# Attention scores, bias and value products on TensorE in a new order: column-tiled score chunks between two value products, bias by transposes

## The chip, the core and the metric

One core of a Trainium2 chip runs the whole program. The metric is device time in microseconds (us), lower is better. TensorE (PE, with its weight loads shown as PEld) multiplies, VectorE (DVE) and ScalarE (ACT) work beside it, GpSimd (POOL) and SyncE (SP) mostly issue DMAs. All of them run from hand-written instruction lists and meet only in semaphores.

## The reference, cut to what matters

A block of a transformer: a modulated layer norm, attention with a shared bias, then a second modulated layer norm and a mixture of experts with a shared expert. The change touches the attention alone. Shapes: 2 sequences of 1024 tokens, 128 channels, 16 heads of 8 channels.

```python
pre = jax.nn.silu(x @ Wpre + bpre)
logits = jnp.einsum('bnc,bmc->bnm', pre, pre) / jnp.sqrt(jnp.float32(c))
score = jnp.einsum('bhnd,bhmd->bhnm', q, k) / jnp.sqrt(jnp.float32(dh))
final_logits = pi[0] * logits[:, None, :, :] + score
attn = jax.nn.softmax(final_logits, axis=-1)
out = jnp.einsum('bhnm,bhmd->bhnd', attn, v)
```

The `logits` are the same for all heads of a sequence. They are symmetric, as both factors are `pre`.

## The kernel before, in words

The attention runs in 8 blocks of 256 queries (`BLOCKS`, four for each sequence), each over 16 heads. Every head's scores are computed twice.

The first time serves the row maximum. A score chunk (`pe_score_chunk`, line 369) is one bf16 matmul of 128 queries by 512 keys; four chunks make a head: two query tiles by two key halves. They go in turn to two PSUM banks. DVE adds the bias logits from SBUF and reduces to a row maximum (`dve_max_chunk`, line 378), and chunk c may be written when DVE is done with chunk c-2 (`ttr_done`). This work runs 11 heads ahead (`LEAD`), so in heads 0 to 4 of a block it belongs to heads 11 to 15 of the same block, and from head 5 on to the next block. After eight heads DVE makes three small operations of the maxima (`dve_max_parts`), TensorE turns them (`pe_max_rows`, line 405), ScalarE copies them (line 414), and SP sends them by DMA into rows of `qd` (lines 422, 424).

The second time, keys stand on the partitions: eight matmuls of 128 keys by 256 queries for a head (line 486), four in each of two steps, into a four-bank area `s2p`. At these the maximum is already subtracted, since `qd` holds it as extra rows. In head 0 of a block each of the eight is preceded by an f32 matmul of `preT` by `pre_blk` (line 484), which puts the bias below it; the later heads add the difference of two heads' scores to what stands in PSUM (the operands hold this head's and the previous one's parts). ScalarE takes the exponential of each step's four tiles (line 544) into `work`.

The value products (`pe_values`, line 449) come one group of four heads later: each is four f32 matmuls with a stationary operand of 9 columns, one for each of the four 32-column parts of the array, for one key tile m. There are eight in a group, one in each step. Each f32 matmul is two instructions.

So a step of `pe_block` is: a chunk, four recomputed scores, a chunk, a value product. TensorE's instructions run in the order written; waits in between are for `ttr_done`, `exp_done` (the exponential two steps back) and, at a group's first product, `av_evac`. In heads 4 and 6 TensorE also turns the last block's outputs (`pe_norm`, line 457) for DVE's `dve_norm` (lines 561, 564). In heads 10 and 11 it computes the bias logits of the block after the next (`pe_logits`, line 348), in f32 from `pre_blk`, and ScalarE copies them to `logits` (line 355). `pre_blk` is a scaled copy of 256 columns of `preT`: for the first two blocks ScalarE makes it (line 1459), for the others POOL (line 1250).

In head 0 to 3 of block 0 there are no value products, and the last group's come after the loop (64 instructions at the end). In block 7 there are no chunks from head 5 on.

Of the kernel before, what the change touches and what calls it, by code (L numbers as in the profile page):

```python
# [10 lines left out]
ALU = mybir.AluOpType  # L11
# [3 lines left out]
P = 128  # L15
C = 128
HEADS = 16
# [50 lines left out]
def build(nc, x, wq, wk, wv, wproj, bproj, wpre, bpre, pi, cond, wmod,  # L68
          router_w, gate_up_w, down_w, shared_gate_w, shared_up_w, shared_down_w, out):
    with ExitStack() as ctx:  # L70
# [24 lines left out]
        pre_blk = sb("pre_blk", [P, 2, QB])  # L95
# [217 lines left out]
        pre_first = sem("pre_first")  # L313
# [3 lines left out]
        pre_loaded = [sem(f"pre_loaded{b}") for b in range(BATCH)]  # L317
# [17 lines left out]
        def pe_logits(pe, blk, j, bank=MISC):  # L335
# [15 lines left out]
        def act_logits(act, blk, j, bank=MISC):  # L351
            t, b, i = blk
            nt, half = j // 2, j % 2
            act.wait_ge(l_done, t * 4 + (j + 1))
# [105 lines left out]
        def pe_block(pe, blk, first=False, last=False):  # L460
            t, b, i = blk
            for h in range(HEADS):
                g = h // GH
                for st in range(2):
# [24 lines left out]
                    if ahead is blk or not last:  # L489
                        pe_score_chunk(pe, ahead, ah, 2 * st + 1)  # L490
                    if not (first and g == 0):

                        if step % 8 == 0:
# [5 lines left out]
                        mm = pe_values(pe, b if g else before(blk)[1], (g - 1) % GROUPS, step % 8)  # L499
                        if step % 8 == 7:  # L500
# [679 lines left out]
        def _(pool):  # L1180
# [66 lines left out]
            for t in range(BLOCKS - 2):  # L1247
                _, b, i = block_at(t + 2)
                pool.wait_ge(s2_done, t * STEPS + 2)
                pool.tensor_scalar(pre_blk[:, t % 2, :], preT[:, b, i * QB:(i + 1) * QB], small[:, 4:5], None,  # L1250
# [348 lines left out]
```

## Time and profile before

| what | us |
|---|---|
| median of 3 runs | 686.09 |
| lowest and highest | 686.05, 689.24 |
| the profiled execution | 685.19 |
| its span | 683.4 |
| TensorE busy | 612.0 |
| VectorE busy | 449.5 |
| ScalarE busy | 369.4 |

The profile is of one execution. Its span runs from the first instruction to the last and is 1.8 us shorter than that execution's own time. A timeline row gives the start, the time from the first start to the last end of its instructions, the engine, the line, the operands and how many instructions were merged; in brackets stands the idle time of the engine before it and what ended it. A matmul is pipelined and its end is modelled, so neighbouring rows overlap: the distance between starts is the cost in a stream. The blocks of attention last from about 93 to 535 us; ahead of them lie the projections, behind them the experts.

### The profile page before, as it was taken

The page shows a single profiled execution, that of the slowest core. Times are in us where ns is not written, and L with a number is a line of the kernel's source. Part 1 is how long each engine was busy: PE and PEld are TensorE (multiplying, and loading weights), DVE is VectorE, ACT ScalarE, POOL GpSimd, SP SyncE. Part 2 cuts the span into 40 slices and gives each one's busy share as a digit, 9 for nine tenths or more (in the row PEclk, how much of TensorE's full clock was granted, in tenths as well). Part 3 has the DMA queues.
Part 4 walks back from the last instruction along what each step waited for, and adds up shares of the span by engine and source line. Part 5 has one row for each costly group of instructions (what it writes and reads, how often), then busy time and mean ns, then how long its engine had stood idle before and what let it go on. Part 6 is the DMA issues. An engine that isn't in the chain of part 4 may idle for free.

```text
span 683.4 us, 11700 instructions
## 1 busy us (share of the span) xinstructions
PE 612.0 (90%) x4489; PEld 292.2 (43%) x4489; DVE 449.5 (66%) x1343; ACT 369.4 (54%) x443; POOL 104.1 (15%) x114
## 2 busy tenths in 40 slices
PE   1699879999999999999999999999999858898980
PEld 1335334444444444444444444444443436346840
DVE  5757529778877867877887786788770386622323
ACT  1446447666665665666566566566578323223420
POOL 8105771100100100000000400000000000450035
PEclk9999989999999999999999999999999985999996
DMA  3151200510421241010010420101007400022323
GB/s 104 23 152 63 78 12 2 89 38 5 61 37 36 39 57 37 2 35 21 17 35 1 115 76 5 37 1 36 25 1 237 133 0 1 24 70 63 107 70 100
DMA packets 44830, 34.93 MB, mean 51 GB/s; under 512 B 4680, under 2 KB 41416, under 8 KB 44680
## 3 DMA queue, kind: packets, MB, share of 16 engines
q1 hardware_dynamic: 36216, 21.77, 11.8%
q0 software_dynamic: 2768, 9.61, 6.5%
q10 hardware_dynamic: 5792, 2.82, 1.5%
q8 instruction: 36, 0.59, 0.4%
q14 instruction: 18, 0.15, 0.1%
HBM read 23.05 MB, written 10.49 MB: 49 GB/s over the span
## 4 chain that ended last, share of the span: by engine, by line
PE 80%; DVE 9%; DMA 3%; ACT 3%; issue 2%; POOL 2%; SPq 0%; POOLq 0%; ACTq 0%; DVEq 0%
PE psum L449 20%; PE psum L369 19%; PE psum L486 16%; PE psum L348 5%; PE psum L484 4%; PE psum L1296 3%; DVE junk L378 3%; PE psum L800 2%; POOL kd L714 2%; PE psum L727 1%; PE psum L457 1%; PE psum L729 1%; PE psum L735 1%; PE psum L1275 1%; DVE work L1525 1%
## 5 line engine op out<-in xcount | busy, mean ns | idle before, releaser
L378 DVE CUSTOM_DVE_ANT_0 junk<-psum,logits 128x512 bf16<-128x512 f32 x512 | 339.6, 690 | 105.6 <-PE psum L369 105.4
L544 ACT ACTIVATE work<-psum 128x1024 f32<-128x1024 f32 x256 | 262.0, 1024 | 129.9 <-PE psum L486 127.2
L369 PE MATMUL psum<-kd,qz 128*128 128x512 bf16 x512 | 194.1, 384 | 3.7 <-DVE row_max L378 1.6
L486 PE MATMUL psum<-qd,kd 128*128 128x256 bf16 x1024 | 162.3, 273 | 0.0
L449 PE MATMUL psum<-work,v_aug 128*9 128x256 f32 x2048 | 157.3, 381 | 0.8 <-ACT av_sb L533 0.8
L486 PEld LDWEIGHTS psum<-qd,kd 128*128 128x128 bf16 x1024 | 98.9, 98 | 49.7 <-issue 15.7
L369 PEld LDWEIGHTS psum<-kd,qz 128*128 128x128 bf16 x512 | 49.6, 97 | 105.7 <-DVE row_max L378 81.9
L449 PEld LDWEIGHTS psum<-work,v_aug 128*9 128x9 f32 x2048 | 31.2, 88 | 78.4 <-issue 75.4
L378 DVE DVE_READ_ACCUMULATOR2_ANT row_max<- 128x1 f32 x512 | 42.2, 82 | 0.0
L348 PE MATMUL psum<-preT,pre_blk 128*128 128x512 f32 x64 | 36.9, 666 | 5.3 <-ACT pre_blk L1459 3.2
L484 PE MATMUL psum<-pre_blk,preT 128*128 128x256 f32 x128 | 37.9, 398 | 3.7 <-DMA qd<-cT 3.7
L1250 POOL TENSOR_SCALAR pre_blk<-preT,small 128x256 f32<-128x256 f32 x6 | 5.5, 921 | 214.1 <-PE psum L486 214.0
L355 ACT ACTIVATE logits<-psum 128x512 f32<-128x512 f32 x32 | 19.1, 597 | 24.6 <-PE psum L348 24.6
L766 DVE TENSOR_TENSOR work<-psum,work 128x512 f32<-128x512 f32 x16 | 11.0, 691 | 24.8 <-PE psum L729 24.8
L484 PEld LDWEIGHTS psum<-pre_blk,preT 128*128 128x128 f32 x128 | 21.5, 200 | 10.9 <-DMA qd<-cT 4.2
L752 ACT ACTIVATE work<-psum 128x512 f32<-128x512 f32 x16 | 9.6, 597 | 28.7 <-PE psum L727 28.7
L1296 PE MATMUL psum<-work,kd 128*128 128x512 bf16 x96 | 23.1, 379 | 0.7 <-ACT logits L355 0.7
L714 POOL DMA_INDIRECT kd<-expert_outputs,pos x16 | 15.5, 971 | 52.8 <-DMA expert_outputs<-kd 48.2
L694 POOL MEMSET work<- 128x128 f32 x1 | 0.2, 204 | 150.8 <-PE psum L449 150.8
L709 POOL DMA_INDIRECT sorted_tokens<-kd,pos x16 | 15.6, 975 | 49.2 <-DVE pos L1094 44.6
L1444 ACT ACTIVATE kd<-psum,crow 128x1024 bf16<-128x1024 f32 x14 | 15.6, 1113 | 13.8 <-PE psum L1296 13.8
L727 PE MATMUL psum<-work,preT 128*128 128x512 f32 x32 | 18.7, 670 | 1.0 <-ACT kd L835 1.0
(184 smaller groups left out, 488.0 us busy)
## 6 DMA issues: line engine op xcount, KB each, us to landing
qd<-q_parts SPq DMA_DIRECT2D x24, 96.0 KB
sorted_tokens<-zero_rows POOLq DMA_DIRECT2D x8, 256.0 KB, 4.2
kd<-L_ffn_gate_up_proj SPq DMA_DIRECT2D x1, 2048.0 KB, 11.9
kd<-sorted_tokens SPq DMA_DIRECT2D x8, 256.0 KB, 2.8
expert_outputs<-kd ACTq DMA_DIRECT2D x8, 256.0 KB, 2.3
qd<-q_parts SPq DMA_DIRECT2D x24, 64.0 KB
k_parts<-work POOLq DMA_DIRECT2D x6, 256.0 KB, 2.6
kd<-k_parts POOLq DMA_DIRECT2D x6, 256.0 KB, 10.9
```

Of the source, the lines that this page charges most:

```text
L348: pe.matmul(psum[:, bank, :], pre_blk[:, t % 2, nt * P:(nt + 1) * P], preT[:, b, half * CH:(half + 1) * CH], start=True, stop=True).then_i ...
L355: act.activation(logits[:, t % 2, nt, half * CH:(half + 1) * CH], psum[:, bank, :], ACT.Copy).then_inc(l_evac, 1)
L369: pe.matmul(psum[:, S1B + c % 2, :], qz[:, h, nt * P:(nt + 1) * P], kd[:, b, h, half * CH:(half + 1) * CH], start=True, stop=True).then_in ...
L378: dve.tensor_tensor_reduce(out=junk[:, c % 2, :], in0=psum[:, S1B + c % 2, :], in1=logits[:, t % 2, nt, half * CH:(half + 1) * CH], scale= ...
L449: mm = pe.matmul(avp[32 * j:32 * j + DH + 1, g % 2, :], v_aug[:, vb, m, g * GH + j, :], probs[:, g % 2, j, m, :], start=(m == 0), stop=(m ...
L484: pe.matmul(s2p[:, m, :], preT[:, b, keys], pre_blk[:, t % 2, :], start=(m % 2 == 0), stop=True, skip_group_check=True)
L486: mm = pe.matmul(s2p[:, m, :], kd[:, b, h, keys], qd[:, h, :], start=False, stop=True, skip_group_check=True)
L544: act.activation(probs[:, g % 2, h % GH, 4 * st:4 * st + 4, :], s2p[:, 4 * st:4 * st + 4, :], ACT.Exp).then_inc(exp_done, 1)
L709: pool.indirect_dma_start(out=sorted_dram, out_offset=bass.IndirectOffsetOnAxis(ap=pos[:, t:t + 1], axis=0), in_=rows[:, t, :], in_offset= ...
L714: pool.indirect_dma_start(out=got[:, t, :], out_offset=None, in_=expert_dram, in_offset=bass.IndirectOffsetOnAxis(ap=pos[:, t:t + 1], axis ...
L727: pe.matmul(psum[:, BANK_G[u], :], w_gT[:, k * P:(k + 1) * P], cols, start=True, stop=True).then_inc(gate_ps, 1)
L1296: mm = pe.matmul(psum[:, bank + half, :], select[:, part, h, :], parts[0][1][:, part, half * CH:(half + 1) * CH], start=(part == 0), stop= ...
```

## The change

It does four things.

1. In heads with value products the two products of a head stand together at the end of its second step. The third and fourth chunk move there too, one ahead of each product.
2. These two chunks (`pe_score_chunk_tiled`) are each written as four matmuls with a stationary operand of 32 queries, whose outputs go to the four 32-partition parts of the same bank. One semaphore count stands behind the last. Heads without value products keep the old order.
3. In head 0 of a block the eight f32 products of line 484 are replaced by 16 f32 transposes of the already computed `logits` (`pe_turned_logits`), four ahead of each two recomputed scores. They add nothing new, as `logits` holds the bias of this block in SBUF for DVE.
4. `pre_blk`, its copies on ScalarE and POOL and their semaphores go. `pe_logits` reads `preT`, and the scale is applied where ScalarE copies the logits out. On POOL the key loads now wait for `c_loaded` alone, and the zeroing DMAs of `sorted_tokens` follow right behind them.

```diff
@@ pe_logits @@
             if j == 0:
-                if t < 2:
-                    pe.wait_ge(pre_first, t + 1)
-                else:
-                    pe.wait_ge(pre_loaded[t % 2], t // 2)
+                pe.wait_ge(pre_out[b], 2)
...
-            pe.matmul(psum[:, bank, :], pre_blk[:, t % 2, nt * P:(nt + 1) * P],
+            at = i * QB + nt * P
+            pe.matmul(psum[:, bank, :], preT[:, b, at:at + P],
                       preT[:, b, half * CH:(half + 1) * CH], start=True, stop=True).then_inc(l_done, 1)
+
+        def pe_turned_logits(pe, blk, m0):
+
+            t, b, i = blk
+            if m0 == 0:
+                pe.wait_ge(l_evac, t * 4 + 4)
+            for n in range(4):
+                m, nt = m0 + n // 2, n % 2
+                pe.matmul(s2p[:, m, nt * P:(nt + 1) * P], logits[:, t % 2, nt, m * P:(m + 1) * P], ident[:, :],
+                          is_transpose=True, start=(n == 0), stop=True, skip_group_check=True)
@@ act_logits @@
             act.activation(logits[:, t % 2, nt, half * CH:(half + 1) * CH], psum[:, bank, :],
-                           ACT.Copy).then_inc(l_evac, 1)
+                           ACT.Copy, scale=small[:, 4:5]).then_inc(l_evac, 1)
...
+        def pe_score_chunk_tiled(pe, blk, h, c):
+
+            t, b, i = blk
+            nt, half = c // 2, c % 2
+            pe.wait_ge(ttr_done, t * CHUNKS + (h * 4 + c - 1))
+            for j in range(4):
+                at = nt * P + 32 * j
+                mm = pe.matmul(psum[32 * j:32 * j + 32, S1B + c % 2, :], qz[:, h, at:at + 32],
+                               kd[:, b, h, half * CH:(half + 1) * CH], start=True, stop=True)
+            mm.then_inc(s1_done, 1)
@@ pe_block @@
-                    if ahead is blk or not last:
+                    more = ahead is blk or not last
+                    values = not (first and g == 0)
+                    if more and (st == 0 or not values):
                         pe_score_chunk(pe, ahead, ah, 2 * st)
...
-                        if h == 0:
-                            pe.matmul(s2p[:, m, :], preT[:, b, keys], pre_blk[:, t % 2, :],
-                                      start=(m % 2 == 0), stop=True, skip_group_check=True)
+                        if h == 0 and m % 2 == 0:
+                            pe_turned_logits(pe, blk, m)
...
-                    if ahead is blk or not last:
-                        pe_score_chunk(pe, ahead, ah, 2 * st + 1)
-                    if not (first and g == 0):
+                    if more and st == 0:
+                        pe_score_chunk(pe, ahead, ah, 1)
+                    elif more and not values:
+                        pe_score_chunk(pe, ahead, ah, 3)
+                    if values and st == 1:
...
-                        mm = pe_values(pe, b if g else before(blk)[1], (g - 1) % GROUPS, step % 8)
+                        for m in range(2 * (h % GH), 2 * (h % GH) + 2):
+                            if more:
+                                pe_score_chunk_tiled(pe, ahead, ah, 2 + m % 2)
+                            mm = pe_values(pe, b if g else before(blk)[1], (g - 1) % GROUPS, m)
@@ scalar @@
-            act.wait_ge(pi_scaled, 1)
-            act.wait_ge(pre_out[0], 2)
-            for t in range(2):
-                act.activation(pre_blk[:, t, :], preT[:, 0, t * QB:(t + 1) * QB], ACT.Copy,
-                               scale=small[:, 4:5]).then_inc(pre_first, 1)
```

On TensorE, this stood before at the last step of head 15 of a block and the start of the next block's head 0 (line 369 a chunk, 486 recomputed scores, 449 a value product, 484 a bias product, which is two instructions in the trace):

```order
L369 MATMUL psum<-kd,qz 128x512
L486 MATMUL psum<-qd,kd 128x256 x4
L369 MATMUL psum<-kd,qz 128x512
L449 MATMUL psum<-work,v_aug 9x256 x4
L369 MATMUL psum<-kd,qz 128x512
L484 MATMUL psum<-pre_blk,preT 128x256
L486 MATMUL psum<-qd,kd 128x256
```

Its first four rows are one step, and each step of the heads ahead of it reads the same. Now the whole of head 15 and the start of the next head 0 stand on TensorE like this (376 a whole chunk, 386 a tiled one, 503 recomputed scores, 467 a value product, 353 a transpose of bias logits):

```order
L376 MATMUL psum<-kd,qz 128x512
L503 MATMUL psum<-qd,kd 128x256 x4
L376 MATMUL psum<-kd,qz 128x512
L503 MATMUL psum<-qd,kd 128x256 x4
L386 MATMUL psum<-kd,qz 32x512 x4
L467 MATMUL psum<-work,v_aug 9x256 x4
L386 MATMUL psum<-kd,qz 32x512 x4
L467 MATMUL psum<-work,v_aug 9x256 x4
L376 MATMUL psum<-kd,qz 128x512
L353 MATMUL psum<-ident,logits 128x128 x4
L503 MATMUL psum<-qd,kd 128x256 x2
```

The products went from the end of each step to the end of the head, two chunks moved between them in another form, and a bias product with one score became four transposes with two scores.

On TensorE in head 14, the transposes of the row maxima (line 405) stood behind a value product before:

```order
L369 MATMUL psum<-kd,qz 128x512
L449 MATMUL psum<-work,v_aug 9x256 x4
L405 MATMUL psum<-ident_b,c_parts 16x128 x2
L369 MATMUL psum<-kd,qz 128x512
L486 MATMUL psum<-qd,kd 128x256 x4
```

Now (line 423) they stand between a whole chunk and recomputed scores:

```order
L376 MATMUL psum<-kd,qz 128x512
L503 MATMUL psum<-qd,kd 128x256 x4
L376 MATMUL psum<-kd,qz 128x512
L423 MATMUL psum<-ident_b,c_parts 16x128 x2
L503 MATMUL psum<-qd,kd 128x256 x4
L386 MATMUL psum<-kd,qz 32x512 x4
```

They kept their place after the first step, but the value product that stood in that step has moved away from them.

## Rows read from the trace of the kernel before

**Rows 1.** The page: busy time of each engine, share of the span, instructions.

```profile
PE 612.0 (90%) x4489; PEld 292.2 (43%) x4489; DVE 449.5 (66%) x1343; ACT 369.4 (54%) x443; POOL 104.1 (15%) x114
```

**Rows 2.** Busy by window: length, PE, PEld, DVE, ACT, POOL, clock, DMA, GB/s.

```profile
264.00:321.00 57.00, 56.99 (x484) 25.22 (x476) 44.44 (x137) 36.48 (x42) 0.92 (x1) 1.00 0.08 22
```

**Rows 3.** Timeline of PE, one step: start, us, engine, line, operands, count.

```profile
272.43 0.39 PE L369 MATMUL psum<-kd,qz 128*128 128x512 bf16 x1
272.65 0.60 PE L486 MATMUL psum<-qd,kd 128*128 128x256 bf16 x4
273.09 0.38 PE L369 MATMUL psum<-kd,qz 128*128 128x512 bf16 x1
273.40 0.62 PE L449 MATMUL psum<-work,v_aug 128*9 128x256 f32 x8
273.95 0.39 PE L369 MATMUL psum<-kd,qz 128*128 128x512 bf16 x1
```

**Rows 4.** Timeline of all engines at 273.48 to 273.50, inside a value product.

```profile
273.40 0.12 PEld L449 LDWEIGHTS psum<-work,v_aug 128*9 128x9 f32 x8 [0.32 <-issue]
273.40 0.40 PE L449 MATMUL psum<-work,v_aug 128*9 128x256 f32 x4
```

**Rows 5.** Timeline, eight value products without anything between, behind the loop.

```profile
539.47 3.64 PE L449 MATMUL psum<-work,v_aug 128*9 128x256 f32 x64
```

**Rows 6.** Timeline of PE, a value product with row-maximum transposes behind it, head 14.

```profile
259.17 0.62 PE L449 MATMUL psum<-work,v_aug 128*9 128x256 f32 x8
259.61 0.28 PE L405 MATMUL psum<-ident_b,c_parts 128*16 128x128 bf16 x2
259.81 0.39 PE L369 MATMUL psum<-kd,qz 128*128 128x512 bf16 x1
```

**Rows 7.** Timeline of PE, head 0 of a block, bias products; then the next block's.

```profile
264.61 0.59 PE L484 MATMUL psum<-pre_blk,preT 128*128 128x256 f32 x2
265.04 0.27 PE L486 MATMUL psum<-qd,kd 128*128 128x256 bf16 x1
265.15 0.60 PE L484 MATMUL psum<-pre_blk,preT 128*128 128x256 f32 x2
...
321.94 0.59 PE L484 MATMUL psum<-pre_blk,preT 128*128 128x256 f32 x2
```

**Rows 8.** Timeline of PE, f32 transposes of 128 by 128: four, then eight.

```profile
283.09 0.66 PE L457 MATMUL psum<-ident,av_sb 128*128 128x128 f32 x4
283.59 0.38 PE L369 MATMUL psum<-kd,qz 128*128 128x512 bf16 x1
...
534.62 1.09 PE L614 MATMUL psum<-ident,kd 128*128 128x128 f32 x8
```

**Rows 9.** Timeline of DVE: a plain chunk, then those around head 4's extra work.

```profile
272.86 0.69 DVE L378 CUSTOM_DVE_ANT_0 junk<-psum,logits 128x512 bf16<-128x512 f32 x1 [0.17 <-PE psum L369]
...
283.27 0.08 DVE L378 DVE_READ_ACCUMULATOR2_ANT row_max<- 128x1 f32 x1
...
283.94 0.25 DVE L561 RECIPROCAL recip<-psum 128x16 f32<-128x16 f32 x1
...
284.43 0.68 DVE L378 CUSTOM_DVE_ANT_0 junk<-psum,logits 128x512 bf16<-128x512 f32 x1
...
285.04 0.68 DVE L378 CUSTOM_DVE_ANT_0 junk<-psum,logits 128x512 bf16<-128x512 f32 x1
```

**Rows 10.** Timeline of ACT, exponentials of block 7: one, then six in a row.

```profile
526.16 1.03 ACT L544 ACTIVATE work<-psum 128x1024 f32<-128x1024 f32 x1
527.62 6.49 ACT L544 ACTIVATE work<-psum 128x1024 f32<-128x1024 f32 x6 [0.43 <-PE psum L486]
```

**Rows 11.** Timeline ahead of the blocks: the first logits.

```profile
30.96 1.26 ACT L1431 ACTIVATE preT<-psum,small 128x512 f32<-128x512 f32 x2
...
33.71 3.64 PE L348 MATMUL psum<-preT,pre_blk 128*128 128x512 f32 x4 [3.19 <-ACT pre_blk L1459]
```

**Rows 12.** Line 484 from 200 to 540 us: idle time before it, times.

```profile
  DMA qd<-cT: 0.2, 1
```

More of the change, by code:

```diff
@@ L94, in build @@
         preT = sb("preT", [P, BATCH, SEQ])
-        pre_blk = sb("pre_blk", [P, 2, QB])
         logits = sb("logits", [P, 2, 2, SEQ])
@@ L312, in build @@
         k_negated = sem("k_negated")
-        pre_first = sem("pre_first")
         q_stored = [sem(f"q_stored{b}") for b in range(BATCH)]
@@ L316, in build @@
         minus_k_loaded = sem("minus_k_loaded")
-        pre_loaded = [sem(f"pre_loaded{b}") for b in range(BATCH)]
         qz_first = sem("qz_first")
@@ L353, in act_logits @@
             nt, half = j // 2, j % 2
+            if t == 0 and j == 0:
+                act.wait_ge(pi_scaled, 1)
             act.wait_ge(l_done, t * 4 + (j + 1))
             act.activation(logits[:, t % 2, nt, half * CH:(half + 1) * CH], psum[:, bank, :],
-                           ACT.Copy).then_inc(l_evac, 1)
+                           ACT.Copy, scale=small[:, 4:5]).then_inc(l_evac, 1)
         def pe_score_chunk(pe, blk, h, c):
@@ L488, in pe_block @@
                     mm.then_inc(s2_done, 1)
-                    if ahead is blk or not last:
-                        pe_score_chunk(pe, ahead, ah, 2 * st + 1)
-                    if not (first and g == 0):
-                        if step % 8 == 0:
+                    if more and st == 0:
[3 more added lines that the diff above has]
+                    if values and st == 1:
+                        if h % GH == 0:
                             pe.wait_ge(exp_done, t * STEPS + 8 * g)
@@ L498, in pe_block @@
                                 pe.wait_ge(av_evac, t * GROUPS + (g - 1))
-                        mm = pe_values(pe, b if g else before(blk)[1], (g - 1) % GROUPS, step % 8)
-                        if step % 8 == 7:
+                        for m in range(2 * (h % GH), 2 * (h % GH) + 2):
+                            if more:
+                                pe_score_chunk_tiled(pe, ahead, ah, 2 + m % 2)
+                            mm = pe_values(pe, b if g else before(blk)[1], (g - 1) % GROUPS, m)
+                        if h % GH == GH - 1:
                             mm.then_inc(av_done, 1)
@@ L1246, in _ @@
             pool.wait_ge(kd1_filled, 3)
[L1247 to L1250, printed above, removed]
-                                   ALU.mult).then_inc(pre_loaded[t % 2], 1)
-                if t == 0:
-                    pool.wait_ge(k_stored, 96)
-                if t < BPB - 1:
-                    pool.wait_ge(c_loaded[1], (t + 1) * 64)
-                    for slot in range(2 * t, 2 * t + 2):
-                        part = K_PART[slot]
-                        pool.dma_start(kd[slot * DH:(slot + 1) * DH, 1, :, :],
-                                       k_dram[0, part * DH:(part + 1) * DH, :, :]).then_inc(k_loaded, 16)
-                        pool.dma_start(kd[PREV + slot * DH:PREV + (slot + 1) * DH, 1, 1:, :],
-                                       k_dram[1, part * DH:(part + 1) * DH, 0:HEADS - 1, :]).then_inc(minus_k_loaded, 16)
+            pool.wait_ge(k_stored, 96)
+            for t in range(BPB - 1):
+                pool.wait_ge(c_loaded[1], (t + 1) * 64)
+                for slot in range(2 * t, 2 * t + 2):
+                    part = K_PART[slot]
+                    pool.dma_start(kd[slot * DH:(slot + 1) * DH, 1, :, :],
+                                   k_dram[0, part * DH:(part + 1) * DH, :, :]).then_inc(k_loaded, 16)
+                    pool.dma_start(kd[PREV + slot * DH:PREV + (slot + 1) * DH, 1, 1:, :],
+                                   k_dram[1, part * DH:(part + 1) * DH, 0:HEADS - 1, :]).then_inc(minus_k_loaded, 16)
             ffn_pool(pool)
```

## The prediction

> **What bounds the kernel now.** I read the page first. TensorE is busy for 612.0 us, 90% of the span, with VectorE at 449.5 and ScalarE at 369.4 [rows 1]. A share over the whole span can mix stages, so the busy time by windows comes next: inside the blocks TensorE fills 56.99 us of 57.00 at a granted clock of 1.00, the 2.4 GHz level, while VectorE has 44.44 and ScalarE 36.48 [rows 2]. So in the blocks every ns on TensorE's path is a ns of the end, as long as the others keep their slack. Ahead and behind of the blocks the change moves little.
>
> Busy is not the same as streaming, though. In the timeline of one step [rows 3] a chunk followed by recomputed scores takes 0.22 (272.43 to 272.65), the four scores 0.44, but a chunk followed by a value product 0.31 and the value product followed by a chunk 0.55. A step is 1.52 and a head 3.04.
>
> **Part 1, what a value product costs beside its streaming.** Sixty-four of its instructions in a row, eight products, take 3.64 from first start to last end [rows 5]; one alone spans 0.62 [rows 3]. So a further product costs (3.64 - 0.62) / 7 = 0.43. In a step it costs 0.55, so leaving it costs 0.12; entering it costs 0.31 - 0.22 = 0.09. Together 0.21 for each stretch of value products. What is it paid for? Not for the change between bf16 and f32: in head 0 a bf16 score is followed by an f32 product after 0.11 (265.04 to 265.15), without a gap [rows 7]. And the row-maximum transposes, which are bf16 but use 16 columns of the array, start 0.44 behind a value product, and the 0.20 up to the next chunk is paid behind them [rows 6]. So it is paid where the array goes between the whole form and the form of 32 columns, whatever the data. The new chunks have the second form. A head then pays 0.21 once instead of twice.
>
> How many heads? Block 0 has 12 with products, blocks 1 to 6 have 96, block 7 has 5 that have chunks too: 113. 113 x 0.21 = 23.7 us off.
>
> **Part 2, the tiled chunk.** No row shows one. Nearest is the value product. It is two passes of four instructions, one for each part of the array; the first four span 0.40 [rows 4], all eight 0.62 [rows 3], so a pass costs 0.22. A stream in it moves 256 columns of 4 bytes. A whole chunk, one stream of 512 columns of 2 bytes, as many bytes, costs 0.22 too [rows 3], so the four streams of a pass run at once and not one after another. A stream of a tiled chunk moves those same 512 columns of 2 bytes: I expect four at once in 0.22, no dearer than the whole chunk. Lower bound of its extra: nothing. Upper bound inside my forecast: 0.03 for each of 226, 7 us. I take zero, as rows 5 show that these parts stream without gaps.
>
> The weight loads are the point to doubt. All eight loads of a value product are done within 0.12 of its start, while its first four matmuls run for 0.40 [rows 4]: the second pass's weights were loaded under the first pass's matmuls, in the same columns and rows. The Trainium skill (TensorE: Matmul & The Clock Gate, What overlaps and what doesn't) says that a load overlaps running matmuls only if it goes to another row group; column tiles share all rows, so by that rule the loads of each tiled chunk would lie open. This trace shows the opposite for f32 with 9 columns; for bf16 with 32 no row here does. That case is a rival below, priced from the row.
>
> **Part 3, the bias.** Before: eight products of 0.43 (264.61 to 265.04) in a block [rows 7]. After: for each two of them (0.86) four f32 transposes. Four such transposes cost 0.50 up to the next chunk (283.09 to 283.59); eight span 1.09 and four 0.66, so four more cost 0.43 [rows 8]. Ends: 0.43 and 0.66, the latter if each four were alone with their whole drain. Even that is below 0.86, so a loss is excluded. I take 0.50, the row with another matmul behind it: 0.36 off for each of 4 x 8 = 32 pairs, 11.5 us (6.4 to 13.8).
>
> **Part 4, what comes in place.** *VectorE.* Chunks in a row cost it 0.61 each (284.43 to 285.04) [rows 9], 2.44 a head. The new head, counted from its first chunk: second chunk 0.66, scores 0.88, third chunk 1.41, product 1.63, fourth chunk 2.06, product 2.28, end 2.83. VectorE starts 0.43 after a chunk's matmul (272.43 to 272.86) and its bank is free some 0.70 later. First chunk: free at 1.13, wanted at 1.41. Second: 1.79, wanted at 2.06. Third: 2.54, wanted at 2.83. So 0.27 to 0.29 is to spare at each: no wait in a plain head. But VectorE ends the fourth chunk 0.27 into the next head. The maximum parts behind it take 0.67 (283.27 to 283.94) and the norm 0.49 (to 284.43) [rows 9]. After head 12 it takes up the next first chunk at 0.94 instead of 0.43, frees the bank at 1.64, and TensorE, wanting it at 1.41, waits 0.2 to 0.3 with the second half of the head queued behind. After head 4 both come, and TensorE's own four transposes (0.50) give half of it back: 0.3 too. Head 6: nothing. So 0.55 a block, seven blocks: 4 us lost (0 to 8).
>
> *Row maxima in head 14.* Behind a value product they cost 0.20 and the product's own leaving of 0.12 falls away [rows 6]. Between whole matmuls they bring an entering and a leaving of their own: 0.21 in seven blocks, 1.5 lost.
>
> *Their way to the next block* (ScalarE's copy, four DMAs on SP's queue) ends two heads later; those two heads get 0.42 shorter, less the 0.21 just named. TensorE waited for it once, 0.2 us [rows 12], so how much is to spare isn't seen: 0 to 0.3 a block; I take 0.7 in all (0 to 2).
>
> *ScalarE* has two exponentials of 1.03 [rows 10] in a head of 2.83 and copies the products once a group; it stays behind TensorE. The scale in the logits' copy lies there too.
>
> *Block 7, heads 5 to 15.* Here exponentials follow each other every (6.49 - 1.03) / 5 = 1.09, of which 1.03 is work [rows 10]. ScalarE is the next bound at once: 0.06 x 2 x 11 = 1.3 at most instead of 2.3. I take 0.8 (0 to 2.3).
>
> *Ahead of the blocks.* The first logits waited for ScalarE's copies until 33.71, 3.19 of idle TensorE; `preT` was ready at 30.96 + 1.26 = 32.22 [rows 11]. 1.3 off (0 to 1.5).
>
> *POOL.* Six small copies go from an engine that was idle. The zeroing DMAs move to block 2 or 3; they could delay the maxima's DMAs once, inside the 2 us above.
>
> **Sum.** 23.7 + 11.5 + 0.8 + 1.3 - 4 - 1.5 - 0.7 = 31.1 off the profiled execution's 685.19: 654.1. The median lies 0.9 above that execution, so 655.0. With all ends at the good side: 23.7 + 13.8 + 2.3 + 1.5 - 1.5 = 39.8, so 646. At the bad side: 23.7 + 6.4 - 7 - 8 - 1.5 - 2 = 11.6, so 674; not all fall together, and the forecast's own range is 646 to 669.
>
> **Rivals.**
>
> *The loads lie open.* If each tiled chunk waits for its four loads, some 0.10 (four of the 0.12 in rows 4), 226 x 0.10 = 23 us come back: 678. For it: another data type, and 32 columns instead of 9. Against it: rows 4. This is what the skill's rule would give; the trace speaks against it. 9%.
>
> *VectorE's slack is gone.* If a chunk's way through VectorE is 0.4 longer than reckoned (a wait inside the tiled stretch keeps the next loads from being drawn forward), TensorE waits 0.1 in each of 113 heads: 11 us, 666. The 0.27 worked out from rows 9 stands against it. 12%.
>
> *The switch is not saved.* If what costs 0.21 is the change between two kinds of operand after all, a head pays it twice as before, between chunk and product: 23.7 fall away, 679. Rows 6 and 7 speak against it. 5%.
>
> *Slower: the four parts of a tiled chunk run one after another.* Then it takes 4 x 0.22 = 0.88 instead of 0.22, 226 x 0.66 = 149 us more: 804. It decides from 31.1 / 226 = 0.14 of extra for a chunk, 0.36 in all. For it: no row has bf16 streams of one and the same operand side by side. Against it: four streams of as many bytes run at once in rows 4. The skill (the same page, Measured speedup vs the span model) has three column tiles of 512 columns at 2.38 times; by its span model, one matmul and 4 ns for each further tile, the extra would be 0.012, an estimate of 2.7 us in all. 4%.
>
> **How the numbers follow.** The forecast has 70%, the rivals 30%. The likeliest time is 655. To leave out no more than 2 in 10, the range reaches from 645 to 672: it takes in the forecast and the second rival, and leaves out the first, third and fourth (18%). A change of 0.5%, 3.4 us, is about what can be told from none. Everything but the last rival is faster by more: faster 0.94, same 0.02 (several bad ends at once), slower 0.04.
>
> **What would show it.** Right: a plain head of 2.83 on TensorE; a tiled chunk followed by a product after 0.22, the product by a tiled chunk after 0.43; only the last product of a head with 0.55; VectorE's idle time small but TensorE's waits for it confined to the heads behind 4 and 12; four transposes in 0.5. Wrong: the tiled chunk's matmuls starting 0.2 apart, weight loads of line 386 starting only when the product ends, TensorE waiting for `row_max` in every head, or the transposes' stretch longer than 0.66. The forecast falls if the block's period doesn't come down from 57.3 (from 264.61 to 321.94 [rows 7]) to 53 or 54.

## The result, and the profile after

| what | before | changed |
|---|---|---|
| median, us | 687.66 (4 runs) | 653.52 (4 runs) |
| lowest and highest | 686.05, 689.88 | 646.48, 657.64 |
| ratio, 95% interval | | 0.9427 [0.9352, 0.9501] |
| profiled execution, span | 685.19, 683.4 | 657.64, 655.9 |

The ratio leaves out the two runs of the changed kernel that lie more than 1.5% above its fastest, the profiled one among them, so it lies below the quotient of the medians; two further series of the same kernel gave 0.9524 and 0.9538, and their profiles show the same stalls (below). The forecast was 655.0 in 645 to 672.

The page's busy times and its line for the instruction queue; these answer to [rows 1], where TensorE had 612.0 us in 4489 matmuls:

```profile
PE 572.9 (87%) x5167; PEld 305.8 (47%) x5167; DVE 450.3 (69%) x1343; ACT 362.5 (55%) x441; POOL 98.4 (15%) x108
...
q8 instruction: 41, 0.67, 0.4%
```

TensorE does 678 matmuls more in 39 us less. That line of the queues stood at 36 packets before; it comes back below.

A plain head on TensorE (start, us, engine, line, tiles, count), to be held against the step in [rows 3]; then a wait for VectorE, the row maxima of head 14, and the starts of two blocks:

```profile
267.58 0.39 PE L376 MATMUL psum<-kd,qz 128*128 128x512 bf16 x1
267.81 0.60 PE L503 MATMUL psum<-qd,kd 128*128 128x256 bf16 x4
268.24 0.38 PE L376 MATMUL psum<-kd,qz 128*128 128x512 bf16 x1
268.46 0.60 PE L503 MATMUL psum<-qd,kd 128*128 128x256 bf16 x4
268.99 0.40 PE L386 MATMUL psum<-kd,qz 128*32 128x512 bf16 x4
269.21 0.61 PE L467 MATMUL psum<-work,v_aug 128*9 128x256 f32 x8
269.65 0.39 PE L386 MATMUL psum<-kd,qz 128*32 128x512 bf16 x4
269.86 0.61 PE L467 MATMUL psum<-work,v_aug 128*9 128x256 f32 x8
270.40 0.39 PE L376 MATMUL psum<-kd,qz 128*128 128x512 bf16 x1
...
305.54 0.40 PE L386 MATMUL psum<-kd,qz 128*32 128x512 bf16 x4 [0.24 <-DVE row_max L396]
...
307.62 0.38 PE L376 MATMUL psum<-kd,qz 128*128 128x512 bf16 x1
307.93 0.28 PE L423 MATMUL psum<-ident_b,c_parts 128*16 128x128 bf16 x2
308.14 0.39 PE L503 MATMUL psum<-qd,kd 128*128 128x256 bf16 x2
...
313.13 0.60 PE L353 MATMUL psum<-ident,logits 128*128 128x128 f32 x4
313.57 0.38 PE L503 MATMUL psum<-qd,kd 128*128 128x256 bf16 x2
...
365.85 0.38 PE L353 MATMUL psum<-ident,logits 128*128 128x128 f32 x2
```

Read distances between starts. The head is 270.40 - 267.58 = 2.82, where it was 3.04. A tiled chunk takes 0.22 to its product (268.99 to 269.21), the first product 0.44 to the next tiled chunk; only the entry (0.53 for scores that take 0.44 elsewhere) and the exit (0.54) pay. Four transposes take 0.44 (313.13 to 313.57). The block is 365.85 - 313.13 = 52.72, down from 57.33 [rows 7].

One row of the timeline with weight loads shows how the tiled chunk is fed, against [rows 4]:

```profile
268.99 0.10 PEld L386 LDWEIGHTS psum<-kd,qz 128*32 128x32 bf16 x4 [0.21 <-DVE row_max L396]
...
269.00 0.32 PEld L467 LDWEIGHTS psum<-work,v_aug 128*9 128x9 f32 x8
```

All four loads are over in 0.10, and the product's eight follow from 269.00 on, while the chunk's matmuls still run until 269.39. The Trainium skill (TensorE: Matmul & The Clock Gate, What overlaps and what doesn't) lets a load overlap running matmuls only where its row group is another. The tiles here share all rows, and the chunk costs 0.22 all the same: the measurement decides, and no load lies open.

So far the forecast. The waits of TensorE in the blocks (line, what was waited for: total, times, longest) show something that it does not have:

```profile
PE psum L386 <- issue: 4.3, 1, 4.3
PE psum L353 <- DMA qd<-cT: 3.7, 1, 3.7
PE psum L386 <- DVE row_max L396: 3.5, 14, 0.3
...
PE psum L503 <- issue: 2.3, 1, 2.3
```

The third is forecast: two waits of 0.25 in each of seven blocks. The second stands ahead of block 0 and was there before. The first and the last have no releaser at all: TensorE stands still in block 2 and in block 0, and nothing that the profile shows holds it:

```profile
137.41 0.27 PE L503 MATMUL psum<-qd,kd 128*128 128x256 bf16 x1 [2.30 <-issue]
...
244.97 0.61 PE L386 MATMUL psum<-kd,qz 128*32 128x512 bf16 x2 [4.34 <-issue]
244.98 1.46 PE L467 MATMUL psum<-work,v_aug 128*9 128x256 f32 x8
```

The second falls between the four matmuls of one chunk (x2 of 4), where no semaphore is waited for; and the product behind it takes 1.46 instead of 0.61, as the granted clock has fallen to its lower level: it is 1.00 from 240.63 to 244.93 and 0.50 from 244.94 to 248.34. Block 2 lasts 59.11 instead of 52.72.

The windows show the stage behind the blocks, which the change does not touch (length, busy PE, PEld, DVE, ACT, POOL, then clock, DMA share, GB/s). Before:

```profile
534.62:683.40 148.78, 109.10 (x517) 67.81 (x513) 68.06 (x175) 37.46 (x63) 32.26 (x38) 0.88 0.19 58
```

And of the changed kernel, half a microsecond shorter:

```profile
507.75:655.90 148.15, 108.75 (x513) 67.72 (x513) 68.10 (x175) 36.81 (x62) 32.25 (x38) 0.88 0.20 60
```

From the starts of blocks 0 and 7 and the end of block 7: blocks 0 to 6 went from 396.38 (93.75 to 490.13) to 373.67 (93.83 to 467.50), block 7 from 44.49 to 40.25, the rest by 0.6: 22.7 + 4.2 + 0.6 = 27.5 of span in this profile.

### The profile page after: what moved, and what is told of

Read it like the earlier page. It is cut to its first block, busy times and chain, and to the rows that moved or that the text cites. A ratio compares the mean times of both kernels' runs of the same rounds, so it can differ in the third digit from the quotient of the medians.

```text
span 655.9 us, 13054 instructions
## 1 busy us (share of the span) xinstructions
PE 572.9 (87%) x5167; PEld 305.8 (47%) x5167; DVE 450.3 (69%) x1343; ACT 362.5 (55%) x441; POOL 98.4 (15%) x108
## 3 DMA queue, kind: packets, MB, share of 16 engines
q10 hardware_dynamic: 5792, 2.82, 1.5%
## 4 chain that ended last, share of the span: by engine, by line
PE 68%; DVE 15%; issue 5%; DMA 5%; ACT 3%; POOL 2%; SPq 1%; POOLq 0%; ACTq 0%; DVEq 0%
PE psum L467 13%; PE psum L503 13%; PE psum L386 9%; PE psum L376 9%; DVE junk L396 6%; PE psum L343 5%; PE psum L1312 3%; PE psum L822 2%; PE psum L353 2%; DMA kd<-L_ffn_down_proj 2%; POOL kd L736 2%; PE psum L749 2%; PE psum L757 1%; PE psum L751 1%; PE psum L1291 1%
## 5 line engine op out<-in xcount | busy, mean ns | idle before, releaser
L566 ACT ACTIVATE work<-psum 128x1024 f32<-128x1024 f32 x256 | 251.1, 1021 | 99.3 <-PE psum L503 98.9
L376 PE MATMUL psum<-kd,qz 128*128 128x512 bf16 x286 | 107.9, 386 | 3.6 <-DVE row_max L396 1.6
L386 PE MATMUL psum<-kd,qz 128*32 128x512 bf16 x904 | 89.8, 385 | 7.8 <-issue 4.3
L467 PEld LDWEIGHTS psum<-work,v_aug 128*9 128x9 f32 x2048 | 51.9, 90 | 42.0 <-issue 3.1
L376 PEld LDWEIGHTS psum<-kd,qz 128*128 128x128 bf16 x286 | 27.9, 97 | 57.0 <-DVE row_max L396 43.7
L386 PEld LDWEIGHTS psum<-kd,qz 128*32 128x32 bf16 x904 | 23.7, 95 | 52.1 <-DVE row_max L396 21.7
L343 PE MATMUL psum<-preT 128*128 128x512 f32 x64 | 35.6, 644 | 4.2 <-ACT logits L362 2.3
L362 ACT ACTIVATE logits<-psum,small 128x512 f32<-128x512 f32 x32 | 21.9, 688 | 19.1 <-PE psum L343 18.8
L353 PE MATMUL psum<-ident,logits 128*128 128x128 f32 x128 | 20.7, 287 | 3.8 <-DMA qd<-cT 3.7
L736 POOL DMA_INDIRECT kd<-expert_outputs,pos x16 | 15.5, 970 | 52.6 <-DMA expert_outputs<-kd 48.1
L555 ACT ACTIVATE av_sb<-psum 128x256 f32<-128x256 f32 x32 | 12.3, 384 | 19.2 <-PE psum L467 19.2
## 6 DMA issues: line engine op xcount, KB each, us to landing
sorted_tokens<-zero_rows POOLq DMA_DIRECT2D x8, 256.0 KB, 11.8
kd<-k_parts POOLq DMA_DIRECT2D x6, 256.0 KB, 11.1
```

The source lines that it names most:

```text
L343: pe.matmul(psum[:, bank, :], preT[:, b, at:at + P], preT[:, b, half * CH:(half + 1) * CH], start=True, stop=True).then_inc(l_done, 1)
L353: pe.matmul(s2p[:, m, nt * P:(nt + 1) * P], logits[:, t % 2, nt, m * P:(m + 1) * P], ident[:, :], is_transpose=True, start=(n == 0), stop= ...
L386: mm = pe.matmul(psum[32 * j:32 * j + 32, S1B + c % 2, :], qz[:, h, at:at + 32], kd[:, b, h, half * CH:(half + 1) * CH], start=True, stop= ...
L467: mm = pe.matmul(avp[32 * j:32 * j + DH + 1, g % 2, :], v_aug[:, vb, m, g * GH + j, :], probs[:, g % 2, j, m, :], start=(m == 0), stop=(m ...
L566: act.activation(probs[:, g % 2, h % GH, 4 * st:4 * st + 4, :], s2p[:, 4 * st:4 * st + 4, :], ACT.Exp).then_inc(exp_done, 1)
L736: pool.indirect_dma_start(out=got[:, t, :], out_offset=None, in_=expert_dram, in_offset=bass.IndirectOffsetOnAxis(ap=pos[:, t:t + 1], axis ...
```

## The experiments

Two questions stood open: what makes TensorE stand still, and whether the gain comes from the terms of the forecast. For the first there were two theories: its instructions come too late (theory A), since the DMAs that load them (queue q8) run beside POOL's; or something in the new stretch itself, or the clock, stops it.

The changed kernel came first again, unaltered.

> The changed kernel unaltered, beside the next ones on the same chip. In its first profile TensorE stood still twice inside the blocks without waiting for any engine: 2.3 us in block 0 and 4.3 us in block 2, both some 10 to 20 us behind DMAs that POOL issued. Theory A: these stalls are late instruction loads of TensorE behind POOL's DMAs and come or go by chance; then this run lies between 646 and 658, and its profile has issue stalls of 0 to 8 us in blocks 0 to 2. Theory B: the stalls are a steady part of the kernel; then both are there again, of the same length, and the time is 657 within 1.

654.06 (653.71 to 654.26), 0.9524 [0.9499, 0.9549]. Stalls of 1.72 and 4.37 stand in the same heads, blocks 0 to 6 take 372.7. The stalls are a property of the program, not of one run, so the half of theory A that lets them come and go by chance falls; the total lies 3 below theory B's 657.

**Zeroing later.** The eight zeroing DMAs of `sorted_tokens` wait until block 5.

```diff
...
+            pool.wait_ge(s2_done, (BLOCKS - 3) * STEPS + 2)
             ffn_pool(pool)
```

> The eight zeroing DMAs of sorted_tokens wait again for the start of block 5, as in the kernel before; nothing else differs from the changed kernel. Theory A (POOL's DMAs hold up TensorE's instruction loads): the 4.3 us stall of block 2 and the slow clock behind it (59.11 against 52.71 for a block) go, 6 us less than the changed kernel where that has the stall; the one in block 0, at the key loads, may stay, 2 us; a new one may come in block 5. 646 to 652. Theory B (the stall belongs to the new order of instructions, not to the DMAs): the stall of block 2 stays, 650 to 658.

655.11 (651.4 to 656.09), 0.953 [0.9494, 0.9565]. Block 2's stall is gone (52.90), block 0's 1.8 stays, and block 7 begins 6.8 earlier (456.96 against 463.77). No stall comes in block 5, where the zeroing now stands by itself. The total did not follow, and 646 to 652 was missed: in the profiled runs the stage behind the blocks took 152.9 instead of 148.8, the same work at a lower granted clock, which takes 4.1 of the 6.8 back; the other runs have no profile:

```profile
496.75:649.66 152.91, 111.59 (x517) 68.74 (x513) 68.17 (x175) 37.27 (x63) 32.69 (x38) 0.86 0.20 59
```

So the stall hangs on POOL's DMAs; the total alone would have told the opposite.

**Key loads one by one.** In blocks 0 to 2 the four key loads of 240 to 256 KB start at four different steps, and the zeroing is spread over block 4 and later.

```diff
             for k in range(MOE_TILES // GRP):
+                pool.wait_ge(s2_done, 4 * STEPS + 8 * k)
...
+                    pool.wait_ge(s2_done, t * STEPS + 17 + 8 * n)
                     pool.dma_start(kd[slot * DH:(slot + 1) * DH, 1, :, :],
...
+                    pool.wait_ge(s2_done, t * STEPS + 21 + 8 * n)
```

> POOL's key loads of blocks 0 to 2 are issued one at a time, four steps apart, and the zeroing DMAs one at a time, eight steps apart, in blocks 4 and 5; nothing else differs from the changed kernel. Theory A: with no burst of DMAs there is no stall of TensorE for its instructions in blocks 0 to 6; 645 to 648, with little scatter. Theory B: stalls stay, 650 to 658.

661.0 (660.09 to 662.95), 0.9629 [0.96, 0.9658], slower than unaltered where 645 to 648 was expected. Both stalls are gone, as late instructions would have it; but three new waits stand at the starts of blocks 1 to 3. One of them, and the sum with the 3.7 ahead of block 0:

```profile
206.25 0.44 PE L353 MATMUL psum<-ident,logits 128*128 128x128 f32 x2 [3.06 <-DMA qd<-cT]
...
PE psum L353 <- DMA qd<-cT: 12.5, 4, 3.7
```

A key load placed near head 14 is on its way, 6.4 us to landing, when the four small DMAs of the row maxima want to go. The issue of one of them lasts 3.60 on SP's queue (from 199.72), where the two behind it last 0.64 and 0.63. The cure was right and its place wrong.

**Before, with the zeroing early.** The old kernel gets POOL's new order: the zeroing DMAs stand right behind block 2's key loads.

```diff
...
+                if t == BPB - 2:
+                    pool.memset(zero_rows[:, :], 0.0).then_inc(consts2, 1)
+                    pool.wait_ge(consts2, 1)
+                    for k in range(MOE_TILES // GRP):
+                        pool.dma_start(sorted_dram[k * GRP * P:(k + 1) * GRP * P, :].rearrange("(t p) c -> p t c", p=P),
+                                       zero_rows[:, :].unsqueeze(1).broadcast_to([P, GRP, C])).then_inc(sorted_zeroed, 16)
```

> The kernel before with the zeroing DMAs issued right behind the key loads of block 2, as in the changed kernel. Tells whether the burst alone stops TensorE or needs the denser instructions of the new order (56 loads and matmuls in a head of 3.04 us before, 68 in 2.82 now, so a fetched stock lasts some 1.3 times as long before). Burst alone: an issue stall of 3 to 5 us in block 2 or 3 and 689 to 693. Density needed: no stall over 0.3 us, 686 to 687.

685.37 (684.37 to 688.23), 0.9987 [0.9953, 1.0021], no stall. The move of the DMAs alone does no harm; it takes the new instruction stream.

**The order alone**, on the kernel before: the products at the head's end with the tiled chunks, bias and POOL as they were.

```diff
-                    if not (first and g == 0):
+                    if values and st == 1:
...
+                        for m in range(2 * (h % GH), 2 * (h % GH) + 2):
+                            if more:
+                                pe_score_chunk_tiled(pe, ahead, ah, 2 + m % 2)
+                            mm = pe_values(pe, b if g else before(blk)[1], (g - 1) % GROUPS, m)
```

> The kernel before with the new order of a head and the tiled chunks alone; bias products, pre_blk and POOL's work as before. Measure: the distance from one block's first bias product to the next one's, 57.33 before and 52.72 with the whole change where nothing stalls. Theory as predicted (a stretch of value products costs 0.21 for entering and leaving, once instead of twice in a head): 57.33 - 16 x 0.22 + 0.2 for the row maxima in head 14 + 0.5 for waits on VectorE = 54.5, and 24 us less minus 4 in all: 663 to 668. Rival (the bias makes most of the gain): 56.5 or more, over 675.

675.1 (665.13 to 678.37), 0.9719 [0.9626, 0.9812]: a wide scatter, and above the 663 to 668 expected, which had no term for stalls. The block says more than the total (line 495 is the bias product here):

```profile
322.31 0.59 PE L495 MATMUL psum<-pre_blk,preT 128*128 128x256 f32 x2
...
376.65 0.59 PE L495 MATMUL psum<-pre_blk,preT 128*128 128x256 f32 x2
...
251.82 0.58 PE L379 MATMUL psum<-kd,qz 128*32 128x512 bf16 x1 [4.25 <-issue]
```

54.35 a block, 2.98 below before. And it stalls, 1.94 and 4.25, with the zeroing not until after 380: the key loads are enough.

**The bias alone**: the changed kernel with the old order of chunks and products, all chunks whole.

```diff
-                    if more and (st == 0 or not values):
+                    if more:
...
-                            if more:
-                                pe_score_chunk_tiled(pe, ahead, ah, 2 + m % 2)
+                        mm = pe_values(pe, b if g else before(blk)[1], (g - 1) % GROUPS, step % 8)
```

> The changed kernel with the old order of a head and whole chunks: transposes in place of bias products, no pre_blk, zeroing DMAs behind the key loads. Theory as predicted, with the 0.44 that four transposes took: 8 x 0.43 - 4 x 0.44 = 1.7 less a block: 55.6 for a block, 1.7 x 8 + 1 = 14 to 15 us in all, 671 to 674. Rival (the bias gives less, its gain was the order's): 56.5 or more for a block, 680 or more. No stall of TensorE for instructions over 0.5, if these need the denser instructions of the new order.

669.21 (668.6 to 670.56), 0.9732 [0.9676, 0.9787], 2 below the range expected; a block of 55.60 (312.91 to 368.51), 1.73 below before, as forecast; no stall. 2.98 + 1.73 = 4.71, and both together gave 4.61: the two parts add up to within 0.1.

**Whole chunks between the products.** The new order, but the third and fourth chunk in the old form.

```diff
-                                pe_score_chunk_tiled(pe, ahead, ah, 2 + m % 2)
+                                pe_score_chunk(pe, ahead, ah, 2 + m % 2)
```

> The changed kernel with the third and fourth chunk as whole matmuls in their new places. Theory (what is saved is the change of the array between the whole form and the form of 32 columns): each of the two value products is entered and left again, 0.21 more a head: 3.04 for a plain head, 52.72 + 16 x 0.22 = 56.2 for a block, 672 to 678 in all. Rival (putting the products to the end of a head saves by itself, the tiling is not needed): 52.7 to 53.2 for a block, 646 to 658.

671.98 (669.99 to 673.98, two runs), 0.9765 [0.9687, 0.9843]. In the tail of a head:

```profile
342.49 0.38 PE L376 MATMUL psum<-kd,qz 128*128 128x512 bf16 x1
342.80 0.62 PE L467 MATMUL psum<-work,v_aug 128*9 128x256 f32 x8
343.35 0.39 PE L376 MATMUL psum<-kd,qz 128*128 128x512 bf16 x1
```

The old 0.31 and 0.55 are back, and the block is 56.42, 3.70 above the changed kernel's: 0.23 for each of 16 heads. The move alone saves nothing, and against the bias alone (55.60) it costs 0.82; the saving comes with the tiled form between the products.

**All chunks tiled.** The first two chunks of a head get the tiled form too, and now stand between whole recomputed scores.

```diff
-                        pe_score_chunk(pe, ahead, ah, 2 * st)
+                        (pe_score_chunk_tiled if values else pe_score_chunk)(pe, ahead, ah, 2 * st)
...
```

> The changed kernel with all four chunks of a head tiled. Theory: the first chunk joins the tiled stretch of the head before at no cost, the second stands alone between whole matmuls and adds an entering and a leaving, 0.21 a head: 3.03 for a plain head, 56.0 for a block, 670 to 680 in all. Rival (a tiled chunk is dearer or cheaper by itself than a whole one): a head off 3.03 by more than 0.05; if the change of form cost nothing, 2.82.

670.67 (670.18 to 671.15, two runs), 0.9746 [0.9675, 0.9817], a block of 56.41. Here line 388 is the tiled chunk, 505 the scores, 469 the product:

```profile
341.86 0.61 PE L505 MATMUL psum<-qd,kd 128*128 128x256 bf16 x4
342.39 0.40 PE L388 MATMUL psum<-kd,qz 128*32 128x512 bf16 x4
342.73 0.61 PE L505 MATMUL psum<-qd,kd 128*128 128x256 bf16 x4
343.27 0.40 PE L388 MATMUL psum<-kd,qz 128*32 128x512 bf16 x4
343.49 0.61 PE L469 MATMUL psum<-work,v_aug 128*9 128x256 f32 x8
...
344.57 0.39 PE L388 MATMUL psum<-kd,qz 128*32 128x512 bf16 x4
344.89 0.28 PE L505 MATMUL psum<-qd,kd 128*128 128x256 bf16 x1
```

The head is 344.89 - 341.86 = 3.03, as forecast. A bf16 chunk between bf16 scores pays 0.53 - 0.44 = 0.09 to enter and 0.34 - 0.22 = 0.12 to leave, exactly what the f32 product paid. Type and operand are out of it: the toll is for the form. The Trainium skill (TensorEngine Tiling (Array Packing), Key Properties) says that changing the tiling mode, not merely the tile, drains TensorE; the trace agrees, at 0.21 for both ways.

**Against the stalls again.** On one chip, four kernels. The changed kernel unaltered:

> The changed kernel unaltered once more, beside the next three. Theory A (an instruction load that falls due while the four key loads of a block are under way comes 10 us late, and TensorE's stock lasts one load of 10.7 us): stalls of 1.5 to 2.5 us in block 0 and about 4 us in block 2, 646 to 658 by where the loads fall.

655.33 (653.08 to 658.82), 0.9538 [0.9513, 0.9563], stalls of 1.85 and 4.26, about the sizes expected. The stock is another: it lasts nearly two packets' time, not one (below).

The row maxima moved to the end of head 13, where they stand behind a value product:

```diff
-                    if h == 14 and st == 0 and not last:
+                    if h == 13 and st == 1 and not last:
...
```

> The changed kernel with the row-maximum transposes of head 14 moved half a head up, behind the last value product of head 13. Theory: behind a value product they need no entering and leaving of their own, 0.2 less in each of seven blocks: 52.50 for a block instead of 52.72, 1.5 us in all. Rival (ScalarE or the maxima's way is disturbed by it): 52.7 or more. The stalls for instructions stay as they are.

654.79 (653.72 to 655.54), 0.9525 [0.9502, 0.9549]; the block is 52.50 (308.60 to 361.10). 0.22 a block, the toll that the forecast put there; in the total it isn't to be told from none. The stall of block 2 did not quite stay, it is 3.32.

The key loads one by one again, now clear of the row maxima (started at steps 1 to 22 of a block's 32, which ends at head 11), the zeroing in blocks 4 and 5:

```diff
-            for t in range(BPB - 1):
-                pool.wait_ge(c_loaded[1], (t + 1) * 64)
...
+            for n, step in enumerate((17, 22, 33, 37, 49, 54, 65, 69, 81, 86, 97, 100)):
+                pool.wait_ge(s2_done, step)
...
+                pool.wait_ge(s2_done, (4 + k // 4) * STEPS + (1, 6, 17, 22)[k % 4])
```

> The changed kernel with POOL's twelve key loads issued one at a time over blocks 0 to 3, in the stretches in which no row maxima are on their way, and the zeroing DMAs one at a time in blocks 4 and 5. Theory A: instruction loads come between them and the maxima are not held up: no stall over 0.4 us on TensorE in blocks 0 to 6, every block 52.7 to 53.0, 645 to 648. Rival (a single key load is enough to hold up the maxima or an instruction load): waits of 1 us or more on qd from cT or for instructions stay, 650 or more.

648.86 (645.74 to 651.06), 0.9439 [0.9413, 0.9466]: 6.5 below the unaltered kernel beside it, and just above the 645 to 648 expected. No stall above 0.3 is left, and blocks 0 to 6 take 364.9 (91.65 to 456.53) against 373.1 (91.36 to 464.43) in the unaltered kernel, 8.2 less. The queues during block 2's key loads (packets, MB, share of 16 engines) in the changed kernel, from 217 to 240, where q8 has no line because it moved nothing:

```profile
q0 software_dynamic: 424, 1.82, 41.3%
q1 hardware_dynamic: 1072, 0.49, 11.1%
```

And here, from 217 to 241:

```profile
q0 software_dynamic: 64, 0.51, 14.1%
q1 hardware_dynamic: 1272, 0.58, 12.2%
q8 instruction: 2, 0.03, 0.5%
```

Both edits together:

> Both edits of the two runs before together. Theory: the gains add, 52.5 for each block, 643 to 646. Rival: as for paced.

643.55 (642.28 to 647.94), 0.9372 [0.9345, 0.9399]: 6.3% faster than before and 11.8 below the unaltered kernel, the best here. The two edits alone gave 6.5 and 0.5; blocks 0 to 6 took 362.5 (90.46 to 452.99), 2.4 less than with the loads alone, and where the other 3 us come from isn't settled. The mean granted clock over the span was 0.97 in three of its six runs and 0.961 in three of the five with the loads alone.

**What the instruction queue shows across the runs.** The starts of q8's packets, read from the traces: the longest gap around POOL's key loads, and TensorE's stall "issue" behind it.

| kernel, block | gap, us | stall, us |
|---|---|---|
| changed, block 2 (all three profiles) | 24.7 | 4.34, 4.37, 4.26 |
| order alone, block 2 | 24.7 | 4.25 |
| row maxima early, block 2 | 23.6 | 3.32 |
| changed, block 0 (the same profiles) | 23.3, 22.4, 22.6 | 2.30, 1.72, 1.85 |
| row maxima early, order alone, block 0 | 22.9, 22.1 | 1.72, 1.94 |
| zeroing later, block 0 and 2 | 22.5, 20.4 | 1.8, none |
| all tiled, block 2 | 19.5 | 0.53 |
| whole chunks, bias alone, before | 18.3, 16.9, 17.9 | none |
| one by one, and paced | 15.5, 15.1 | none |

Packets are 16 KB (0.67 MB / 41). The queue is TensorE's own: 36, 41 and 47 packets go with the 8978, 10334 and 11685 matmuls and weight loads of the kernel before, the changed one and the one with all chunks tiled, 249 to 252 for each packet. They come every 11 us with two tiled chunks in a head (medians of 10.9 to 11.1) and every 14 to 15 with whole chunks. That fits the count: a head has 34 matmuls and 34 weight loads in 2.82 now, against 28 and 28 in 3.04, and 11 / 2.82 x 68 = 265, 14.5 / 3.04 x 56 = 267: a packet holds the same number of instructions either way. A gap stalls TensorE by about what it exceeds 20 to 21, nearly two packets' time; with all chunks tiled, where they come every 10.0, from 19. Before, two packets would last some 29 us, and no gap came near.

Two more readings tie the stalls to the late packets. Each stall begins 22.8 to 24.5 after the start of the packet ahead of the gap and ends 3.3 to 3.9 after the start of the late one, all twelve of them. And TensorE stops at the same place of its list each time: after 594 weight loads in block 0 (six profiles), after 1733 or 1734 in block 2 (five, the order alone and the row maxima early among them). The late packet of block 2 is the ninth behind that of block 0, and 1139 loads with as many matmuls are 253 for each of nine packets. So the late instructions stand as the cause: TensorE stops at the end of a packet, goes on when the next has come, and with POOL's bursts taken apart the stalls go. The stretch itself falls as a cause: in other heads it runs without a stop. So does the clock, which falls after a stall has begun, not ahead of it. Why a packet comes late (the engines' share, or the order in which they serve the queues) isn't shown.

## Why the prediction was right, and where it was not

The total, 655.0, met 653.5, 654.1 and 655.3, but that it came so close is luck: two misses cancel.

- **The switch** is right, in place and in size: a toll of 0.21 for each stretch of the 32-column form, paid once instead of twice. Measured 0.22 a head (3.04 to 2.82), 0.23 with whole chunks put back. The two rivals about it fall: loads do not lie open (386 to 467 in 0.22), and type or operand is not what is paid for (all tiled). The tiles do run at once.
- **The tiled chunk at nothing** is right: 0.22, as a whole one.
- **VectorE**: the waits came where they were put, in the heads behind 4 and 12 of seven blocks and 0.25 each, 3.5 in all for the 4 reckoned. Its rival falls; plain heads don't wait.
- **Row maxima in head 14** are right: 0.21 a block forecast, 0.22 measured by moving them away. Their way to the next block cost nothing (0.2 once, as before) instead of 0.7.
- **The bias** was mis-sized: four transposes with two scores behind them take 0.44, not the 0.50 that was taken from [rows 8]; its lower end of 0.43 was nearer. 0.86 - 0.44 = 0.42, four times 1.68 a block; the block alone shows 1.73. 11.5 should have been 13.8, the term's own good end.
- **The plain block**: with 0.225 between the two measured sizes of the switch, 16 x 0.225 + 1.73 - 0.50 - 0.22 = 4.61, and 4.61 was measured (0.22 and 0.23 give 4.53 and 4.69); by the forecast's terms it was 3.36 + 1.44 - 0.55 - 0.21 - 0.1 = 3.94.
- **Block 7** was mis-sized: 4.24 instead of 1.05 + 1.44 + 0.8 = 3.3. Heads 0 to 4 gave 2.87 (18.98 to 16.11) where the switch and the bias had 2.49. Heads 5 to 15 gave 1.37 (25.51 to 24.14), more than the 0.8 taken and than the 1.3 set as the most. The step that failed there is that "1.03 is work" sets ScalarE's floor. Its exponentials now follow each other faster than that:

```profile
491.23 3.84 ACT L566 ACTIVATE work<-psum 128x1024 f32<-128x1024 f32 x4
495.39 3.90 ACT L566 ACTIVATE work<-psum 128x1024 f32<-128x1024 f32 x4 [0.33 <-PE psum L503]
```

  (3.84 - 1.02) / 3 = 0.94. The duration in a row overlaps its neighbours', as with TensorE; [rows 10] held a distance set by TensorE, and the floor lay lower.
- **Ahead of the blocks** was mis-sized too: 2.66 instead of 1.3 (0 to 1.5). The start of block 0 hides it (93.83 in the first profile, 93.75 before, 91.06 and 91.65 in others), as the work ahead of `preT` ends at another time in each run: `preT` was ready at 32.22 before [rows 11] and at 34.96 here. From there to block 0 it takes 61.53 and 58.87; the three profiles of kernels with the copies have 61.25 to 61.54, the eleven without them 58.86 to 58.89. The wait for the copies is 1.34 of it (33.71 - 32.22 against 35.11 - 34.96). For the rest the forecast has no term: the first logits took 3.64 [rows 11] at a granted clock of 0.50 (33.70 to 37.10), behind 3.19 of idle time. Now the clock there is 1.00:

```profile
35.11 1.96 PE L343 MATMUL psum<-preT 128*128 128x512 f32 x4 [1.85 <-ACT preT L1447]
```

- **POOL** is the step that failed outright. The prediction says of the zeroing DMAs that "they could delay the maxima's DMAs once, inside the 2 us above". The maxima weren't delayed; POOL's DMAs held up TensorE's own instructions. And the zeroing is only a part of it: the key loads, which the change hardly moved, do it alone once TensorE takes its instructions faster (the order alone). By the difference to the paced kernel, 373.1 - 364.9, this cost 8.2, a loss with no term in the sum.

In the blocks, then, the clean gain over blocks 0 to 6 is 396.38 - 364.9 = 31.5, where the terms of the forecast give 108 x 0.21 + 28 x 0.36 - 4 - 1.5 - 0.7 = 26.6. They were 4.9 too small, block 7 and the stretch ahead of the blocks another 0.9 and 1.4, and a loss of 8.2 was forgotten.

## What to carry to other kernels

Where a stream switches between the whole array and a tiled form, count the stretches and not the instructions: work of the other kind may be rewritten into the same form to fill a gap between them, and it has to be next to it, since in any other place the same rewriting pays the toll anew. When an edit multiplies an engine's instructions, look at the instruction queue as at any other, and at what else moves in bulk when its packets fall due. Judge an edit by the stage that it touches: here the block's period told 0.2 us apart where totals scattered by 5.

## What the runs showed of the hardware that was not expected

- TensorE can run dry of instructions: gaps of 22 to 25 us between 16 KB packets, beside four loads of 240 to 256 KB from POOL that took 11 to 13 us to land, left it idle for 1.7 to 4.4 us. The granted clock fell to 0.50 with six of the twelve stalls, the five of 3.32 to 4.37 and one of 1.94, each time after the stall had begun (block 2 lost 59.11 - 52.72 = 6.4 to a stall of 4.34).
- With a single load of 240 or 256 KB on its way, TensorE waited 2.8 to 3.1 us for the small DMAs of the row maxima, and the issue of one lasted 3.60 instead of 0.64.
- The stage behind the blocks, the same work in all, took 148.2 us at a granted clock of 0.88 and 152.9 at 0.86. Such a swing hid 4.1 of a gain of 6.8 in one experiment.
